# Convolution passes of a graph network: attributes as rows, filter and positive part in PSUM, rings of four

**Trace summary.** One profiled execution on the slowest core, in us unless ns is written; L12 is line 12 of the kernel. 1 busy time (PEld: TensorE's weight loads), 2 busy tenths in 40 slices (PEclk: granted clock), 3 DMA queues, 4 the chain that ended last, 5 costly groups with the idle time before them and its releaser, 6 DMA issues. The chain is left out here.

```text
span 12599.8 us, 186527 instructions
## 1 busy us (share of the span) xinstructions
PE 8749.8 (69%) x47714; PEld 6990.3 (55%) x47715; DVE 6590.0 (52%) x20214; ACT 3548.6 (28%) x7308; POOL 8412.5 (67%) x8580
## 2 busy tenths in 40 slices
PE   2379988997333333457777776788787778888886
PEld 1256666666333333446666664666666546666665
DVE  7944444445222222445444446555555556777776
ACT  0000000003000000211111113666666546666665
POOL 0066677765777777677777774777777637777773
PEclk6555555556555555655555556777878777777777
DMA  1021111113111111322222223222222222222222
GB/s 44 18 63 47 48 48 48 48 47 90 52 52 52 52 52 52 110 63 65 65 66 65 65 65 100 70 71 70 70 70 70 64 55 70 70 70 70 70 71 69
DMA packets 546043, 789.00 MB, mean 63 GB/s; under 512 B 202335, under 2 KB 387167, under 8 KB 545805
## 3 DMA queue, kind: packets, MB, share of 16 engines
q0 software_dynamic: 280224, 595.14, 18.4%
q1 hardware_dynamic: 252510, 186.06, 5.3%
q10 hardware_dynamic: 13200, 6.56, 0.2%
HBM read 722.36 MB, written 71.15 MB: 63 GB/s over the span
## 5 line engine op out<-in xcount | busy, mean ns | idle before, releaser
L626 POOL DMA_INDIRECT e_rows<-table,e_idx x3328 | 3179.9, 955 | 1894.5 <-issue 1026.5
L626 POOL DMA_INDIRECT c_rows<-table,c_idx x3328 | 3268.7, 982 | 1288.8 <-issue 1049.6
L594 PE MATMUL e_ps<-e_hot,e_rows 128*128 128x64 f32 x6656 | 1782.6, 414 | 1399.6 <-DMA e_rows<-table,e_idx 1367.3
L594 PEld LDWEIGHTS e_ps<-e_hot,e_rows 128*128 128x128 f32 x6656 | 1480.2, 306 | 1719.0 <-issue 1671.7
L1288 POOL DMA_INDIRECT so_rows<-table,so_idx x1664 | 1734.9, 1043 | 520.1 <-issue 506.8
L2276 PEld LDWEIGHTS c_ps<-c_w,c_act_t 128*128 128x128 f32 x6656 | 1252.9, 290 | 842.7 <-issue 467.7
L2276 PE MATMUL c_ps<-c_w,c_act_t 128*128 128x128 f32 x6656 | 1361.2, 388 | 415.6 <-DVE c_act_t L2171 415.2
L619 DVE TENSOR_TENSOR acc<-acc,e_ps 128x64 f32 x832 | 184.4, 222 | 2417.6 <-PEq L690 2386.3
L656 ACT COPY e_idx<-src_idx 128x8 int32 x416 | 82.1, 198 | 4372.0 <-PEq L690 4300.0
L2269 PE MATMUL c_ps<-c_attr_t,c_w 50*128 50x512 f32 x1664 | 955.3, 700 | 396.3 <-ACT c_attr_t L2327 288.8
L2350 DVE TENSOR_TENSOR c_filt<-c_ps,c_b 128x512 f32<-128x512 f32 x832 | 536.1, 686 | 1003.5 <-DMA c_rows<-table,c_idx 984.9
(11 more groups left out here) (340 smaller groups left out, 12761.0 us busy)
## 6 DMA issues: line engine op xcount, KB each, us to landing
c_attr<-in_edge_attr SPq DMA_DIRECT2D x414, 200.0 KB
e_rows<-table,e_idx POOLq DMA_INDIRECT x3328
c_rows<-table,c_idx POOLq DMA_INDIRECT x3328
so_rows<-table,so_idx POOLq DMA_INDIRECT x1664
so_loc_t<-loc_rows SPq DMA_DIRECT2D x208, 128.0 KB
n_x<-x SPq DMA_DIRECT2D x75, 256.0 KB, 3.5
x<-n_out POOLq DMA_DIRECT2D x75, 256.0 KB, 3.1
table<-n_tab POOLq DMA_DIRECT2D x50, 256.0 KB, 3.1
```

The lines of the kernel that those rows point to most:

```text
L594: nc.tensor.matmul(out[:, at:at + SLOTS], left(k), hot[:, g.par, k, 0:SLOTS], start=self.apart or k % QUAD == 0, stop=self.apart or k % QU ...
L626: pool.indirect_dma_start(out=out[:, g.par, k, :], out_offset=None, in_=table[:, :], in_offset=bass.IndirectOffsetOnAxis(ap=idx[:, g.par, ...
```

**Starting point.**

| what | value |
|---|---|
| median of three runs | 12610.25 us (12566.68 to 12611.1) |
| the profiled execution, its time | 12601.64 us |
| its span | 12599.8 us |
| PE busy | 8749.8 us (69%) |
| DVE busy | 6590.0 us (52%) |
| ACT busy | 3548.6 us (28%) |
| POOL busy | 8412.5 us (67%) |
| mean granted TensorE clock | 0.637 |
| first and last gather of the two passes start at | 7886.3 and 12414.4 us |

**Reference program.**

```python
for l in range(2):
    h = hcat @ lin1_w[l] + lin1_b[l]
    W = ssp(edge_attr @ mlp1_w[l] + mlp1_b[l]) @ mlp2_w[l] + mlp2_b[l]   # ssp(x) = softplus(x) - log 2
    W = W * C[:, None]                     # C: cutoff, one number for each edge
    xm = h @ conv1_w[l]
    msg = xm[src] * W
    agg = segment_sum(msg, dst)
    ...
```

**Change tried.** Attributes are stored in DRAM with attributes as rows (50 x 212,992, padded with zeros) and loaded straight into `attr_t`, in two buffers; the transposes, their ScalarE copies and their PSUM are gone. The positive part is written over its PSUM input, the filter over the second product's PSUM. The second pass's constant row is copied to PSUM once. Gathered rows and indices have four slots in place of two.

```diff
-        rows_, hot, idx = ph.sb("rows", [P, 2, G, D]), ph.sb("hot", [P, 2, G, P]), ph.sb("idx", [P, 2, G], I32)
-        attr, attr_t = ph.sb("attr", [P, 2, G, K]), ph.sb("attr_t", [K, GE])
-        act_t, filt, msg = ph.sb("act_t", [D, 2, GE]), ph.sb("filt", [P, 2, CT, D]), ph.sb("msg", [P, 2, G, D])
+        R = 4
+        rows_, hot, idx = ph.sb("rows", [P, R, G, D]), ph.sb("hot", [P, 2, G, P]), ph.sb("idx", [P, R, G], I32)
+        attr_t, act_t, msg = ph.sb("attr_t", [K, 2, GE]), ph.sb("act_t", [D, 2, GE]), ph.sb("msg", [P, 2, G, D])
+        size, log = ph.sb("size", [D, 2, CH]), ph.sb("log", [D, 2, CH])
+        ps_row = ph.ps("ps_row", [P, CH])
...
 # sync
+                sp.wait_ge(half["first_done"][1], g.no + 1)
+                sp.dma_start(attr_t[:, g.par, :], ins["edge_attr_50"][:, bass.ds(g.no * GE, GE)]).then_inc(pair["attr_in"][g.par], 16)
...
 # gpsimd
-                pool.wait_ge(pair["idx_staged"][g.par], g.rnd + 1)
-                pool.wait_ge(pair["msg_ready"][g.par], g.rnd + 1)
+                pool.wait_ge(one["idx_staged"], g.no + 1)
+                pool.wait_ge(one["msg_all"], g.no + 1)
...
 # tensor
-                        pe.wait_ge(half["turned_copied"][0], u.no + 2)
-                        pe.wait_ge(half["turned_copied"][1], u.no + 2)
-                        pe.wait_ge(half["first_read"][h], u.no + 1)
-                        nc.tensor.matmul(ps_1[h][:, :], w1[:, :], attr_t[:, h * CH:(h + 1) * CH], start=True, stop=True).then_inc(half["first_done"][h], 1)
+                        pe.wait_ge(half["ssp_used"][h], u.no + 1)
+                        nc.tensor.matmul(ps_1[h][:, :], w1[:, :], attr_t[:, u.par, h * CH:(h + 1) * CH], start=True, stop=True).then_inc(half["first_done"][h], 1)
...
-                            last = nc.tensor.transpose(ps_t[h][:, j * P:(j + 1) * P], attr[:, t.par, h * CT + j, :], m.ident[:, :])
...
 # scalar
-                        nc.scalar.activation(ssp.pos[:, h, :], ps_1[h][:, :], ACT.Relu, bias=b1[:, 0:1])
-                        nc.scalar.activation(ssp.neg[:, h, :], ps_1[h][:, :], ACT.Abs, bias=b1[:, 0:1]).then_inc(half["first_read"][h], 1)
+                        nc.scalar.activation(size[:, h, :], ps_1[h][:, :], ACT.Abs, bias=b1[:, 0:1]).then_inc(half["sized"][h], 1)
+                        nc.scalar.activation(ps_1[h][:, :], ps_1[h][:, :], ACT.Relu, bias=b1[:, 0:1])
...
-                        nc.scalar.copy(out, ps_t[h][:, :].rearrange("f (j p) -> f j p", j=CT)).then_inc(half["turned_copied"][h], 1)
...
 # vector
+                nc.vector.tensor_copy(ps_row[:, 0:D], m.row1[:, :]).then_inc(one["row_set"], 1)
...
-                        nc.vector.tensor_tensor(filt[:, h, :, :], ps_2[h][:, :, :], b2[:, :].unsqueeze(1).to_broadcast([P, CT, D]), ALU.add).then_inc(half["filter_read"][h], 1)
+                        nc.vector.tensor_tensor(ps_2[h][:, :, :], ps_2[h][:, :, :], b2[:, :].unsqueeze(1).to_broadcast([P, CT, D]), ALU.add).then_inc(half["filter_read"][h], 1)
...
-                            nc.vector.tensor_tensor(part, part, m.row1[:, :].unsqueeze(1).to_broadcast([P, CT, D]), ALU.add).then_inc(half["row_added"][h], 1)
+                            nc.vector.tensor_tensor(part, part, ps_row[:, 0:D].unsqueeze(1).to_broadcast([P, CT, D]), ALU.add).then_inc(half["row_added"][h], 1)
...
-                        nc.vector.tensor_tensor(msg[:, a.par, h * CT:(h + 1) * CT, :], filt[:, h, :, :], rows_[:, a.par, h * CT:(h + 1) * CT, :], ALU.mult).then_inc(half["msg_half"][h], 1)
+                        nc.vector.tensor_tensor(msg[:, a.par, h * CT:(h + 1) * CT, :], ps_2[h][:, :, :], rows_[:, a.slot, h * CT:(h + 1) * CT, :], ALU.mult).then_inc(half["msg_half"][h], 1)
...
-                        ssp.vector(act_t[:, u.par, h * CH:(h + 1) * CH], h).then_inc(half["ssp_used"][h], 1)
+                        nc.vector.scalar_tensor_tensor(act_t[:, u.par, h * CH:(h + 1) * CH], ps_1[h][:, :], -LN2, log[:, h, :],
+                                                       ALU.add, ALU.add).then_inc(half["ssp_used"][h], 1)
```

More of the change, by code:

```diff
@@ L2157, in _ @@
             nc.scalar.activation(u[:, :], k[:, :], ACT.Sin, bias=half_pi[:, 0:1], scale=-1.0).then_inc(sined, 1)
[L2162 to L2171, removed]
 def continuous_conv(nc, z, m, ins, layer):
@@ L2184, in continuous_conv @@
         w1, w2, b1, b2 = ph.sb("w1", [K, D]), ph.sb("w2", [D, D]), ph.sb("b1", [D, 1]), ph.sb("b2", [P, D])
-        rows_, hot, idx = ph.sb("rows", [P, 2, G, D]), ph.sb("hot", [P, 2, G, P]), ph.sb("idx", [P, 2, G], I32)
-        attr, attr_t = ph.sb("attr", [P, 2, G, K]), ph.sb("attr_t", [K, GE])
-        act_t, filt, msg = ph.sb("act_t", [D, 2, GE]), ph.sb("filt", [P, 2, CT, D]), ph.sb("msg", [P, 2, G, D])
-        ssp = Ssp(nc, ph)
-        ps_t = [ph.ps(f"ps_t{i}", [K, CH]) for i in range(2)]
+        R = 4
[3 more added lines that the diff above has]
+        ps_row = ph.ps("ps_row", [P, CH])
         ps_1 = [ph.ps(f"ps_1{i}", [D, CH]) for i in range(2)]
@@ L2193, in continuous_conv @@
         pair = {n: [ph.sem(f"{n}{i}") for i in range(2)] for n in (
-            "idx_staged", "rows_in", "attr_in", "attr_read", "msg_ready", "summed")}
+            "attr_in", "msg_ready", "summed")}
+        rows_in = [ph.sem(f"rows_in{i}") for i in range(R)]
         half = {n: [ph.sem(f"{n}{i}") for i in range(2)] for n in (
-            "turned", "turned_copied", "first_done", "first_read", "exp_done", "ssp_ready", "ssp_used", "filter_done", "filter_read", "msg_half", "row_added")}
-        one = {n: ph.sem(n) for n in ("w_in", "gather_begun", "turning", "attr_part")}
+            "first_done", "sized", "exp_done", "ssp_ready", "ssp_used", "filter_done", "filter_read", "msg_half", "row_added")}
+        one = {n: ph.sem(n) for n in ("w_in", "gather_begun", "idx_staged", "msg_all", "row_set")}
         windows = Windows(nc, ctx, m, z, name, [(m.acc, ps, P, ALU.add)])
         block = ctx.enter_context(nc.Block())
[L2203 to L2207, removed]
         @block.sync
@@ L2214, in _ @@
                 sp.dma_start(dst, src, allow_slow_non_contiguous=True).then_inc(one["w_in"], 16)
-            flat = lambda a: a.rearrange("p j f -> p (j f)")
             def load(f):
                 g = f(0)
[L2220 to L2242, removed]
+                sp.wait_ge(half["first_done"][1], g.no + 1)
+                sp.dma_start(attr_t[:, g.par, :], ins["edge_attr_50"][:, bass.ds(g.no * GE, GE)]).then_inc(pair["attr_in"][g.par], 16)
+            pipeline(sp, NG, 0, load)
         @block.gpsimd
@@ L2247, in run @@
                 g = f(0)
-                pool.wait_ge(pair["idx_staged"][g.par], g.rnd + 1)
-                pool.wait_ge(pair["msg_ready"][g.par], g.rnd + 1)
+                pool.wait_ge(one["idx_staged"], g.no + 1)
+                pool.wait_ge(one["msg_all"], g.no + 1)
                 pool.sem_inc(one["gather_begun"], 1)
-                gather(nc, pool, m.table3, idx, rows_, g, pair["rows_in"])
-            pipeline(pool, NG, 0, run)
+                for k in range(G):
+                    pool.indirect_dma_start(out=rows_[:, g.slot, k, :], out_offset=None, in_=m.table3[:, :],
+                                            in_offset=bass.IndirectOffsetOnAxis(ap=idx[:, g.slot, k:k + 1], axis=0)).then_inc(rows_in[g.slot], 16)
+            pipeline4(pool, NG, 0, run)
         @block.tensor
@@ L2258, in _ @@
             for par in range(2):
-                pe.sem_inc(pair["attr_read"][par], 1)
                 pe.sem_inc(pair["summed"][par], 1)
+                pe.sem_inc(half["first_done"][par], 2)
             pe.wait_ge(one["w_in"], 64)
@@ L2264, in run @@
                 if u := f(2):
+                    pe.wait_ge(pair["attr_in"][u.par], u.rnd * 16 + 16)
                     for h in range(2):
-                        pe.wait_ge(half["turned_copied"][0], u.no + 2)
-                        pe.wait_ge(half["turned_copied"][1], u.no + 2)
-                        pe.wait_ge(half["first_read"][h], u.no + 1)
-                        nc.tensor.matmul(ps_1[h][:, :], w1[:, :], attr_t[:, h * CH:(h + 1) * CH], start=True, stop=True).then_inc(half["first_done"][h], 1)
+                        pe.wait_ge(half["ssp_used"][h], u.no + 1)
+                        nc.tensor.matmul(ps_1[h][:, :], w1[:, :], attr_t[:, u.par, h * CH:(h + 1) * CH], start=True, stop=True).then_inc(half["first_done"][h], 1)
                 if a := f(1):
@@ L2272, in run @@
                         pe.wait_ge(half["ssp_used"][h], a.no + 2)
-                        pe.wait_ge(half["filter_read"][h], a.no + 1)
+                        pe.wait_ge(half["msg_half"][h], a.no + 1)
                         for k in range(CT):
@@ L2277, in run @@
                         last.then_inc(half["filter_done"][h], 1)
[L2278 to L2283, removed]
-                            last = nc.tensor.transpose(ps_t[h][:, j * P:(j + 1) * P], attr[:, t.par, h * CT + j, :], m.ident[:, :])
-                        last.then_inc(half["turned"][h], 1)
```

(48 more changed lines are left out.)

**Predicted.** GpSimd's gathers were taken to bound both passes, with 191 us to save; the first pass gaining its 95 us in full and the second about half gave 150 us off 12610: 12460 us, 8 in 10 between 12380 and 12570.

**Outcome.** Run time went up by 0.91%.

After the change the kernel takes 12711.41 us (median of four runs, 12691.03 to 12734.32) against 12607.02 us before in the same comparison: 1.0091 times as long, 95% interval 1.0063 to 1.0118. It became slower by about 104 us. The profiled execution took 12691.03 us, its span is 12689.2 us, and the mean granted clock of TensorE went from 0.637 to 0.591.

A forecast was written before the change was run, and what follows sets the result against it.

The forecast's parts named there:

- GpSimd set the pace: Both passes: GpSimd's gathers and the gaps with nothing to wait for take 4318 us, 10.4 us per group of eight.
- shorter gathers would pay: Both passes: nearly all gathers at 0.94 us with 0.30 us between them, 4127 us, 191 us less than before.
- the first pass would gain 95 us in full: First pass: loop estimated at 9 us a group, under GpSimd's 9.9 us, so its 95 us gain comes in full.
- the loop would take some 10.3 us in the second pass: Second pass: loop with the row addition takes some 10.3 us a group, about today's pace, so about half is gained.
- the strongest way to the other side: TensorE at lower clock: both products some 2 us longer, second-pass loop 11.5 to 12 us, kernel near 12780 us; slower 0.07.
- Rings of four: Four slots for gathered rows and indices: should hide GpSimd's other short waits, some tens of us.

**Why the prediction was wrong.**

The main cause: the change lets the positive part overwrite the PSUM of the first product, so the next first product must wait until VectorE has used it. In the second pass this closes a loop (first product, second product, filter addition, row addition, message product, activation sum) that takes 11.37 us a group, where before the change GpSimd's gathers had set 10.40. With the positive part in SBUF and the first product released by ScalarE's reads the kernel took 12519.74 us; with the positive part in SBUF and the wait for VectorE kept it took 12781.72 us. Nothing but the wait differs between them, and with it opened the second pass went from 2381.6 to 2117.1 us. The changed kernel took 12711.41 us, the kernel before 12607.02. TensorE's lower clock makes the closed loop longer: with eight transposes of a constant put back to occupy TensorE, the second pass lost 84 us in place of 200.

- That GpSimd set the pace and that shorter gathers would pay: right. A gather that began while VectorE worked on two SBUF tiles had taken 1.29 us in the rows read; with one of the two in PSUM it takes 0.94. The mean fell from 982 to 944 ns, 126.5 us over both passes, and the longest from 2.71 to 1.10 us. The Trainium skill (SBUF — State Buffer, Who interferes with whom) states that a VectorE instruction with two SBUF inputs contends with a GpSimd instruction that reads SBUF, and that one with a single SBUF input, outside the two-port modes, does not. The trace agrees if a gather, whose indices lie in SBUF, counts as such an instruction: 0.94 us inside the product and the activation sum after the change, and 1.18 us inside the activation sum where it got two SBUF inputs again. The same section infers that `tensor_tensor` doesn't stall the generation of descriptors; for these gathers the measurement says otherwise.
- That the first pass would gain 95 us in full: right, but with less room than thought. With the node stage it took 95.5 us less. The loop, put at 9 us there under GpSimd's 9.9, was in fact about as long as the gathers: from 7920 to 9900 us VectorE's filter additions waited 293 times for the second product and 53 times for gathered rows.
- That the loop would take some 10.3 us in the second pass, about today's pace, so that this pass still gained about half: this step failed, in the size of a term. The first product was counted at 2.40 us, read from a stretch with a granted clock of 0.80. In the closed loop TensorE waits for VectorE before it, the mean clock of the second pass is 0.65, and the first product takes 3.46 us a group (576.3 us for 667 matmuls, four a group). That is 1.06 us more than was counted, about what separates 10.3 from the 11.37 measured (how much overlap the estimate took off was not itemised, so this match is not exact). The second product had been counted at 3.77 us, read at a clock of 0.50, and stayed there. So the pass took 200 us more, not some 50 less.
- That TensorE would run at the lower clock with the transposes gone and the kernel end slower, near 12780 us: this was named as the strongest way to the other side and came true at a little over half its size. It was given too small a chance, since the estimate had put the loop next to GpSimd's pace with the first product's duration from a higher clock. Eight transposes of a constant, whose results nothing uses, raised the clock of the second pass from 0.65 to 0.77 and brought the kernel to 12563.37 us; the second pass gave back 116 of its 200 us, and the 84 that were left are the closed loop without most of the lower clock. The clock matters through the loop: with the loop opened it was only 0.71 in the second pass, and that pass was faster than before the change.
- Rings of four were expected to hide short waits only. They do help: with two slots, but rounds still of four, the kernel took 12760.93 us against 12711.41 with four. Their price was not foreseen: rounds of four groups make VectorE stand idle for about 4 us at every fourth group of the second pass. With two slots and rounds of two it took 12692.82 us, 68 us less than with two slots and rounds of four.

These shares overlap and do not add up: opening the loop alone gave back more than the whole loss, while the clock (116 us of the second pass) and the long round (67 us) act on the same loop. With the loop open neither was varied, but that trace shows them off the path: GpSimd waited for nothing but the 0.30 us between gathers in the second pass, with the clock at 0.71 and VectorE still idle for up to 5.8 us at every fourth group.

**What to carry to other kernels.**

A buffer saved by writing in place moves the release of that buffer from its first reader to its last. Before doing it, write down the loop that the new wait closes, through every engine in order, and compare its length with the present pace; take its durations, row by row with the granted clock of their stretch, for the clock that the engine will have when it waits in that loop, not for the one it has now. Work that is off the critical path may still be what keeps TensorE's clock up, as the eight transposes were here (0.65 without, 0.77 with), so removing it is not always free.

**What was not expected of the hardware.**

A loop body can become too long. With four groups a round VectorE sat idle for about 4 us, for nothing the profile names, at every fourth group of the second pass; with two groups a round the longest such gap was 1.4 us. The row of the page for instruction fetches (packets, MB, share of 16 engines) shows what goes with it, after the change and then with two slots and rounds of two:

```profile
q14 instruction: 318, 2.61, 0.1%
```

```profile
q14 instruction: 63, 0.52, 0.0%
```

Some 2.1 MB of instructions are fetched again, about 40 KB for each of 51 rounds. They lie where the gaps lie: from 10400 to 12300 us there are 208 such packets after the change and none with rounds of two, and from 7900 to 9900 us, after the change, 2. The first pass, whose round lacks the row addition's instructions, shows no such gap (longest 1.3 us). That the fetch is what VectorE waits for is argued from these rows and not shown by a wait. The Trainium skill describes such a stall (Runtime: NRT & Kernel Launch, Instruction fetch mechanics): a taken branch to a target outside the two pages held forces a fetch before execution goes on. No run here shows which fetch belongs to which engine.

The first product's time goes by the granted clock of its stretch. With the loop opened, in the second pass:

```profile
11519.93:11521.91 1.98, 1.98 (x5) 0.74 (x5) 1.74 (x4) 0.44 (x2) 1.37 (x3) 1.00 0.13 39
```

The same four matmuls take 1.98 us at a clock of 1.00 (2.4 GHz), 2.40 at 0.80, 2.98 at 0.64 and 3.61 at 0.53, close to half speed (1.2 GHz). The idle time just before them does not give that order: 0.33, 1.98, 1.58 and 1.17 us.

Two gathers show how long VectorE's two SBUF inputs hold one. Before the change the gather at 9006.27 began 0.47 us before the message product's end and took 0.35 us longer than the usual 0.94; with the positive part back in SBUF the gather at 11521.81 began 0.36 us before the activation sum's end and took 0.24 us longer. Both times the extra is 0.12 us less than what was left of the operation, which fits a gather that is held until that operation ends.
